# Two-layer graph attention with layer norm: the mask goes to GpSimd, the low halves of the probabilities to VectorE, keys in runs of 64, the last tile transposed by TensorE

## The diff under test

Three things change together. GpSimd multiplies the probabilities by the mask and VectorE subtracts to get `probsT_lo`, where it was the other way round; each moves to another place in its engine's order. The columns of a bank of scores are taken in runs of 64 keys instead of 32, and the transposes, the tiles of `wh` and the columns of the projection follow. The last tile of the second layer keeps its keys in natural order, is not moved by DMA, and is transposed by TensorE into PSUM, from where ScalarE and VectorE make the two halves.

```diff
--- before.py
+++ after.py
@@ -122,6 +124,9 @@
         probsT_ready = sem("probsT_ready")
         probsT_hi_ready = sem("probsT_hi_ready")
         probsT_split = sem("probsT_split")
+        last_transposed = sem("last_transposed")
+        last_hi_ready = sem("last_hi_ready")
+        last_split = sem("last_split")
         probsT_used = sem("probsT_used")
         pv_lo_ready = sem("pv_lo_ready")
         pv_rest_ready = sem("pv_rest_ready")
@@ -156,7 +161,20 @@
             return slice(2 * u * P, 2 * (u + 1) * P)
 
         def keys_of_bank(keys, k, c):
-            return keys[:, k, :].rearrange("p (m c r) -> p c m r", c=C, r=BLK)[:, c, :, :]
+            return keys[:, k, :].rearrange("p (m c r) -> p c m r", c=C, r=2 * BLK)[:, c, :, :]
+        LAST = L * T - 1
+
+        def natural(l, s):
+            return isinstance(s, int) and l * T + s == LAST
+
+
+        def keys_of_tile(keys, k, h, i, e):
+            return keys[:, k, pair_cols(4 * h + i)].rearrange("p (q e) -> p e q", e=2)[:, e, :]
+
+        def wh_part(v):
+
+            h, f, e = v // 4, v // 2 % 2, v % 2
+            return h, f, e, slice(JB * (2 * h + e) + 2 * f, JB * (2 * h + e) + 2 * f + 2)
 
         def moves_done(g):
 
@@ -213,7 +231,8 @@
                         if last:
                             store_out(2 * u + b - 4, b)
                 for s in range(T - 2, T):
-                    move_quadrants(l, s, s % 2)
+                    if not natural(l, s):
+                        move_quadrants(l, s, s % 2)
                     if last:
                         store_out(s - 4, s % 2)
                     else:
@@ -246,10 +265,16 @@
                 nc.gpsimd.tensor_tensor(yT_lo[:, b, :, :], yT[:, s, :, :], yT_hi[:, b, :, :].bitcast(F32),
                                         ALU.subtract).then_inc(yT_split, 1)
 
-            def split_probsT(l, t, j):
-                pool.wait_ge(probsT_hi_ready, C * (l * T + t) + j + 1)
-                nc.gpsimd.tensor_tensor(probsT_lo[:, j, :], probsT[:, j, :], probsT_hi[:, j, :].bitcast(F32),
-                                        ALU.subtract).then_inc(probsT_split, 1)
+            def mask(l, s, b):
+                g = l * T + s
+                pool.wait_ge(adj_loaded[b], 8 * (g - b) + 16)
+                for c in range(C):
+                    chunk = probs[:, c * BANK:(c + 1) * BANK].rearrange("p (m r) -> p m r", r=2 * BLK)
+                    allowed = adj_sb[:, b, :].rearrange("p (m c r) -> p c m r", c=C, r=2 * BLK)[:, c, :, :]
+                    if natural(l, s):
+                        allowed = adj_sb[:, b, c * BANK:(c + 1) * BANK].rearrange("p (m r) -> p m r", r=2 * BLK)
+                    pool.wait_ge(probs_ready, C * g + c + 1)
+                    nc.gpsimd.tensor_tensor(chunk, chunk, allowed, ALU.mult).then_inc(masked, 1)
 
             def add_x(l, t, b):
                 pool.wait_ge(pv_lo_ready, l * T + t + 1)
@@ -269,20 +294,16 @@
                 nc.gpsimd.tensor_tensor(inv_std[:, b:b + 1], var_eps[:, b:b + 1], minus_half[:],
                                         ALU.pow).then_inc(inv_std_ready, 1)
 
-            def step(l, s, b, split_next=True, values=True, finishing=True):
+            def step(l, s, b, split_next=True, finishing=True, scoring=True):
 
                 if split_next:
                     split_y(l, s + 1, 1 - b)
                 if finishing:
                     add_x(l, s - 3, 1 - b)
-                if values:
-                    split_probsT(l, s - 2, 0)
-                    split_probsT(l, s - 2, 1)
-                if finishing and l == L - 1:
-                    add_resid(s - 3, 1 - b)
-                if values:
-                    split_probsT(l, s - 2, 2)
-                    split_probsT(l, s - 2, 3)
+                    if l == L - 1:
+                        add_resid(s - 3, 1 - b)
+                if scoring:
+                    mask(l, s, b)
                 if finishing and l == L - 1:
                     inverse_std(s - 3, 1 - b)
 
@@ -291,14 +312,14 @@
             for l in range(L):
                 split_y(l, 0, 0)
                 for s in range(4):
-                    step(l, s, s % 2, values=s >= 2, finishing=s >= 3)
+                    step(l, s, s % 2, finishing=s >= 3)
                 with pool.Fori(2, T // 2 - 1) as u:
                     for b in range(2):
                         step(l, 2 * u + b, b)
                 step(l, T - 2, 0)
                 step(l, T - 1, 1, split_next=False)
-                step(l, T, 0, split_next=False)
-                step(l, T + 1, 1, split_next=False)
+                step(l, T, 0, split_next=False, scoring=False)
+                step(l, T + 1, 1, split_next=False, scoring=False)
                 if l < L - 1:
                     add_x(l, T - 1, 1)
                 else:
@@ -321,7 +342,8 @@
 
             def wh_round(l, v):
                 act.wait_ge(wh_ready, l * U + v + 1)
-                nc.scalar.copy(wh[:, 2 * v:2 * v + 2, 0:D], by_k(pv[:, v % 2, :])).then_inc(wh_hi_ready, 1)
+                *_, tiles = wh_part(v)
+                nc.scalar.copy(wh[:, tiles, 0:D], by_k(pv[:, v % 2, :])).then_inc(wh_hi_ready, 1)
 
             def store_y(l, n):
                 act.wait_ge(y_ready, K * (l * C + n) + 1)
@@ -362,6 +384,11 @@
                     act.wait_ge(probsT_split, C * (g - 1) + j + 1)
                 nc.scalar.copy(probsT_hi[:, j, :], probsT[:, j, :]).then_inc(probsT_hi_ready, 1)
 
+            def round_last(j):
+                act.wait_ge(last_transposed, j + 1)
+                act.wait_ge(probsT_used, C * (LAST - 1) + j + 1)
+                nc.scalar.copy(probsT_hi[:, j, :], scores[:, j, :]).then_inc(last_hi_ready, 1)
+
             def exponentials(l, s, b):
                 g = l * T + s
                 act.wait_ge(neg_max_ready, g + 1)
@@ -395,7 +422,8 @@
                         round_probsT(l, s - 2, j)
                 if scoring:
                     exponentials(l, s, b)
-                    move_last_quadrants(l, s, b)
+                    if not natural(l, s):
+                        move_last_quadrants(l, s, b)
 
             keys_round(0, 0)
             wT_round(0, 0)
@@ -436,8 +464,12 @@
                 step(l, T - 2, 0)
                 if last:
                     step(l, T - 1, 1, split_next=False)
-                    step(l, T, 0, split_next=False, scoring=False)
-                    step(l, T + 1, 1, split_next=False, scoring=False)
+                    for j in range(C):
+                        round_probsT(l, T - 2, j)
+                    scale_pv_lo(l, T - 3, 1)
+                    for j in range(C):
+                        round_last(j)
+                    scale_pv_lo(l, T - 2, 0)
                 else:
                     step(l, T - 1, 1, split_next=False, scoring=False)
                     keys_round(l + 1, 0)
@@ -479,8 +511,9 @@
 
             def wh_rest(l, v):
                 dve.wait_ge(wh_hi_ready, l * U + v + 1)
-                nc.vector.tensor_tensor(wh[:, 2 * v:2 * v + 2, D:2 * D], by_k(pv[:, v % 2, :]),
-                                        wh[:, 2 * v:2 * v + 2, 0:D].bitcast(F32),
+                *_, tiles = wh_part(v)
+                nc.vector.tensor_tensor(wh[:, tiles, D:2 * D], by_k(pv[:, v % 2, :]),
+                                        wh[:, tiles, 0:D].bitcast(F32),
                                         ALU.subtract).then_inc(wh_split, 1)
 
             def store_y(l, n):
@@ -499,15 +532,6 @@
                 dve.wait_ge(bank_max_ready, C * (l * T + s + 1))
                 nc.vector.tensor_reduce(neg_max[:, b:b + 1], bank_max[:, b, :], AX_X, ALU.max,
                                         negate=True).then_inc(neg_max_ready, 1)
-
-            def mask(l, s, b):
-                g = l * T + s
-                dve.wait_ge(adj_loaded[b], 8 * (g - b) + 16)
-                for c in range(C):
-                    chunk = probs[:, c * BANK:(c + 1) * BANK].rearrange("p (m r) -> p m r", r=BLK)
-                    allowed = adj_sb[:, b, :].rearrange("p (m c r) -> p c m r", c=C, r=BLK)[:, c, :, :]
-                    dve.wait_ge(probs_ready, C * g + c + 1)
-                    nc.vector.tensor_tensor(chunk, chunk, allowed, ALU.mult).then_inc(masked, 1)
 
             def invert_sum(l, t, b):
                 nc.vector.tensor_reduce(row_sum[:, b:b + 1], bank_sum[:, b, :], AX_X,
@@ -523,9 +547,20 @@
                     if not (isinstance(t, int) and g == 0):
                         dve.wait_ge(probsT_split, C * (g - 1) + j + 1)
                     nc.vector.transpose(
-                        probsT[:, j, :].rearrange("p (m a q) -> p a m q", m=JB, a=A),
-                        moved[:, b, :, j * P:(j + 1) * P].rearrange("p a (m r) -> p a m r", m=JB)
+                        probsT[:, j, :].rearrange("p (i a q) -> p a i q", i=JB, a=A),
+                        moved[:, b, :, (j // 2) * D:(j // 2 + 1) * D].rearrange("p a (i r e) -> p e a i r", i=JB, e=2)
```

(70 more changed lines are left out.)

## What the kernel has to compute

```python
def _gat_layer(x, W, adj):
    proj = x @ W
    Wh, Ws = jnp.split(proj, 2, axis=-1)
    scores = Wh @ Ws.T
    a = jax.nn.softmax(scores, axis=-1) * adj
    out = a @ Wh
    out = out + x
    return jax.nn.leaky_relu(out, NEG_SLOPE)      # NEG_SLOPE = 0.01

def reference(x, adj, L0_gnn_W_stack):            # (2048, 256), (2048, 2048), (2, 256, 512), all f32
    y = x
    for l in range(2):
        y = _gat_layer(y, L0_gnn_W_stack[l], adj)
    return _layernorm(x + y, axis=-1)             # eps 1e-05, no scale, no shift
```

## Baseline

| | before |
|---|---|
| median of 3 runs | 453.07 us (451.76 to 455.84) |
| the profiled execution's own time | 455.54 us |
| its span | 453.7 us |
| busy, share of the span | TensorE 95%, VectorE 76%, GpSimd 55%, ScalarE 46% |
| mean granted clock of TensorE | 0.985 |
| masks (L510, VectorE) | 128 of 814 ns on average |
| low halves of the probabilities (L251, GpSimd) | 128 of 1343 ns |
| exponentials (L371, ScalarE) | 128 of 689 ns |
| low halves of y (L246), addition of x (L256), GpSimd | 739 ns and 737 ns each |
| first mask of the last tile; end of the last instruction on the chain | 425.63 us; 451.55 us |

### Profiler output for the unedited kernel

How to read it: one execution, slowest core, us unless ns; L and a number is a source line. 1 busy time by engine, 2 the same in 40 slices (tenths; PEclk the granted TensorE clock), 3 DMA queues, 4 the chain that set the end, 5 groups by cost and what they waited for, 6 DMA issues and landing times.

```text
span 453.7 us, 7977 instructions
## 1 busy us (share of the span) xinstructions
PE 432.0 (95%) x2212; PEld 360.7 (80%) x2212; DVE 344.7 (76%) x639; ACT 207.6 (46%) x494; POOL 248.6 (55%) x250
## 2 busy tenths in 40 slices
PE   6979999999999999999998999999999999999684
PEld 6968878888888888888787877788887878788574
DVE  2544787887888777788543578998999999899963
ACT  3522454455555545454523345544545454544530
POOL 2101055555565656554640016877777777777785
PEclk9999999999999999999999999999999999999978
DMA  8400675657666666666400275767666666666421
GB/s 269 194 0 1 162 222 180 198 167 216 194 193 193 183 190 180 191 185 181 134 1 0 53 208 171 202 174 203 187 202 188 199 191 199 188 201 181 118 67 35
DMA packets 34165, 72.64 MB, mean 160 GB/s; under 512 B 9056, under 2 KB 13152, under 8 KB 30048
## 3 DMA queue, kind: packets, MB, share of 16 engines
q1 hardware_dynamic: 28000, 63.99, 47.0%
q10 hardware_dynamic: 6144, 8.40, 7.3%
HBM read 36.70 MB, written 2.10 MB: 86 GB/s over the span
## 4 chain that ended last, share of the span: by engine, by line
PE 68%; DVE 14%; POOL 6%; issue 3%; ACT 3%; ACTq 2%; DMA 2%; POOLq 0%; SPq 0%; DVEq 0%
PE pv L780 19%; PE pv L787 11%; PE scores L764 9%; PE scores L762 9%; PE scores L763 9%; DVE probs L510 5%; POOL probsT_lo L251 4%; DVE bank_max L495 4%; ACTq L384 2%; PE scores L743 2%; PE scores L745 2%; PE scores L744 2%; DMA x_all<-in_x_dram 2%; DVE wh L482 1%; PE tp L708 1%
## 5 line engine op out<-in xcount | busy, mean ns | idle before, releaser
L251 POOL TENSOR_TENSOR probsT_lo<-probsT,probsT_hi 128x512 fp32r<-128x512 f32 x128 | 168.5, 1343 | 3.1 <-ACT probsT_hi L363 3.1
L780 PE MATMUL pv<-wh,probsT_hi 128*128 128x512 f32 x496 | 137.1, 398 | 5.0 <-ACT probsT_hi L363 5.0
L371 ACT ACTIVATE probs<-scores,neg_max 128x512 f32<-128x512 f32 x128 | 86.4, 689 | 97.0 <-DVE neg_max L500 96.9
L510 DVE TENSOR_TENSOR probs<-probs,adj_sb 128x512 f32<-128x512 f32 x128 | 97.8, 814 | 18.1 <-ACT probs L371 17.8
L246 POOL TENSOR_TENSOR yT_lo<-yT,yT_hi 128x256 fp32r<-128x256 f32 x32 | 23.7, 739 | 158.5 <-ACT yT_hi L344 158.5
L780 PEld LDWEIGHTS pv<-wh,probsT_hi 128*128 128x128 f32 x496 | 87.7, 191 | 20.2 <-issue 6.2
L762 PE MATMUL scores<-keys_hi,yT_hi 128*128 128x512 f32 x256 | 102.6, 401 | 0.0
L764 PE MATMUL scores<-keys_hi,yT_lo 128*128 128x512 f32 x256 | 102.6, 401 | 0.0
L763 PE MATMUL scores<-keys_lo,yT_hi 128*128 128x512 f32 x256 | 102.3, 400 | 0.0
L787 PEld LDWEIGHTS pv<-wh,probsT_lo 128*128 128x128 f32 x512 | 77.6, 191 | 17.1 <-POOL probsT_lo L251 7.4
L495 DVE TENSOR_REDUCE bank_max<-scores 128x1 f32<-128x512 f32 x128 | 82.8, 679 | 10.7 <-PE scores L764 10.3
(11 more groups left out here) (67 smaller groups left out, 353.8 us busy)
## 6 DMA issues: line engine op xcount, KB each, us to landing
adj_sb<-in_adj_dram SPq DMA_DIRECT2D x32, 1024.0 KB, 5.2
moved<-probs SPq DMA_DIRECT2D x384, 64.0 KB, 2.0
moved<-probs ACTq DMA_DIRECT2D x128, 64.0 KB, 2.2
out_dram<-normed SPq DMA_DIRECT2D x16, 128.0 KB, 4.8
moved<-in_L_gnn_W_stack_dram SPq DMA_DIRECT2D x2, 512.0 KB, 7.2
x_all<-in_x_dram SPq DMA_DIRECT2D x2, 512.0 KB, 7.7
x_all<-in_x_dram SPq DMA_DIRECT2D x1, 768.0 KB, 9.9
x_all<-in_x_dram SPq DMA_DIRECT2D x1, 256.0 KB, 2.8
```

The lines of the kernel that those rows point to most:

```text
L251: nc.gpsimd.tensor_tensor(probsT_lo[:, j, :], probsT[:, j, :], probsT_hi[:, j, :].bitcast(F32), ALU.subtract).then_inc(probsT_split, 1)
L371: nc.scalar.activation(probs[:, c * BANK:(c + 1) * BANK], scores[:, c, :], ACT.Exp, bias=neg_max[:, b:b + 1], accum_out=bank_sum[:, b, c:c ...
L510: nc.vector.tensor_tensor(chunk, chunk, allowed, ALU.mult).then_inc(masked, 1)
L780: nc.tensor.matmul(pv[:, b, :], hi, wh[:, m, :], start=first and i == 0, stop=False)
```

## Expected

TensorE was taken to pace the steady loop, with layer two's chain exceeding its step: 453 + 15 (layer two) - 2 (absorbed) - 2 (layer one's waits) - 4 (tail) - 1 (keys) = 459 us, range 447 to 468.

## On the chip

Run time went up by 21.8%.

| | before | after |
|---|---|---|
| median | 452.91 us (4 runs) | 551.88 us (550.46 to 554.14, 4 runs) |
| ratio | 1 | 1.2178, 95% interval 1.2103 to 1.2253 |
| span of the profiled execution | 453.7 us | 552.0 us |
| busy, TensorE / VectorE / GpSimd / ScalarE | 95 / 76 / 55 / 46% | 83 / 60 / 43 / 38% |

The account below looks back on a forecast made before the run.

Parts of the forecast that it names:

- One closed chain: Layer two, each step: masks, variance sum and power, low half and x, pv_sum to neg_max, exponential, masks again; about 12.7 us.
- GpSimd's work moves from a side path into a loop: Layer two: GpSimd's masks, 5.3 us a tile, join a closed chain, adding 15 us over twelve steps, about 2 us absorbed.
- VectorE gains little: VectorE, each tile: four masks leave and four low-half subtractions of about the same cost come in.
- In layer one the chain stays near 11.1 us and just fits: Layer one: the chain lacks the 1.6 us of variance sum and power; fewer waits on GpSimd's low halves may return 2 us.
- The strongest way to the other side: GpSimd a tenth shorter or more overlap: layer two stays at TensorE's pace, 445 us; faster by over 1% had chance 0.19.
- The tail and the keys' longer runs: Last tile's first mask to the end: 26 us become 22, -4 us; keys' longer runs may give 1 us.

## Review

### Why the prediction was wrong

The forecast was 459 us, between 447 and 468, so slower by 6 us; the measured time is 551.9, slower by 99. One closed chain was followed, and a longer one was missed. That the kernel would be slower was given a chance of 0.55; it came out, but from a chain that does not set the time of the changed kernel, and so by luck.

**The main cause.** The exchange closes a ring through three queues that run in program order. ScalarE issues one quarter of the moves of each tile, and each issue waits for its mask. With the masks on GpSimd (5.03 us a tile from 0.85 us after the first exponential starts; VectorE took 2.5 to 3.7) ScalarE stands in its queue until they end, and behind that stand the rounding of y, the scaling of pv_lo and the four roundings of the probabilities. VectorE's subtractions need those roundings, and in VectorE's queue they stand ahead of pv_sum and the maxima, which need nothing of them. The maxima release the next exponentials, and those the next masks: 14.49 us in a looped step of layer one, where the whole step took 11.1 on average before; layer two's looped steps take 14.5 to 14.9. In the order of the ring these are 0.85 us from the first exponential to the first mask, 5.03 of masks, 0.82 until ScalarE has issued its last move and starts to round y, 0.67 for the rounding of y and the scaling, 0.64 for the first rounding of the probabilities, 2.97 of subtractions and 3.51 for pv_sum, the maxima and the hand-over to the next exponentials. With the exchange alone undone the kernel took 449.6 us. With the masks left on GpSimd and only ScalarE's issue moved one step later it took 493.4; with only VectorE's subtractions moved behind the maxima 526.0; with both 482.1. What is left of the loss in that last kernel stands in GpSimd's own chain, with masks of 6.1 us.

**"GpSimd's work moves from a side path into a loop": right, but it was the wrong loop.** The forecast's chain went from the last mask to GpSimd's own small operations and then to VectorE. That chain exists: with ScalarE's issue one step later and VectorE's subtractions behind the maxima, layer two ran at 12.7 us a step, the forecast's number, if with masks of 6.1 us where 5.3 were forecast and with the variance sum and the power at 0.8 us where 1.6 were; so that number was met by two errors that nearly cancel. In the changed kernel it is hidden behind the longer ring. The step that failed is the chain itself: the order of instructions was followed on GpSimd, on VectorE only from pv_sum on, and not on ScalarE, which was idle for half of the time. So the wait of ScalarE's queue for the masks and the subtractions ahead of pv_sum were put at nothing, and the step came out as 12.7 us in layer two and 11.1 in layer one instead of 14.5 and more in both. The chain of waits of the kernel before shows the link in its plainest form:

```profile
416.17 1.29 DVE probs L510 x2
417.46 0.98 ACTq L384
418.45 0.04 issue
418.49 0.87 ACTq L384
419.35 0.04 issue
419.39 0.04 ACTq L351
419.43 0.05 issue
419.48 0.48 ACT pv_lo L352
```

Mask, issue of a move, issue of a move, pv_lo (in this chain L510 is the mask and L384 ScalarE's issue; columns are start us and us): the masks released ScalarE's queue before the change too. There, with masks of 2.5 to 3.7 us and no subtractions of VectorE in it, the ring fitted into steps of 10.5 to 12.0 us.

**"VectorE gains little", as an exchange of equal costs: the cost was right, the place was left out.** The subtraction took 806 ns on average and the mask had taken 814. But the mask stood last in VectorE's step, and the subtractions stand ahead of pv_sum and the maxima and wait for ScalarE. VectorE stood idle for 130.5 us in all before them.

**"In layer one the chain stays near 11.1 us and just fits": wrong.** Layer one lost 51.5 us from its first to its last neg_max, more than the 46.7 of layer two, for the ring through ScalarE is as long in both layers, and layer one's steps were the shorter ones before.

**"The strongest way to the other side" put the doubt on the wrong side.** It weighed shorter masks and had no case for a longer ring. The collision of the two engines was not priced either. A 128x512 subtraction with both operands in SBUF took 0.68 us alone and up to 1.78 us beside GpSimd; reading one operand from PSUM it took 0.680 to 0.694 us in all 80 cases, and with that the kernel with ScalarE's issue one step later fell from 493.4 to 463.3 us. The Trainium skill, "SBUF — State Buffer", section "Who interferes with whom", says that a VectorE instruction with two SBUF inputs contends with a GpSimd instruction that reads SBUF, and that one with at most one SBUF input, outside the 2-port modes, does not; the runs agree, with the numbers just given. In the changed kernel itself the same edit gave back only 11.9 us of 99, since ScalarE's wait kept the two engines mostly apart: the four subtractions of a step took 3.05 us there, and 2.48 us with the operand from PSUM.

**The tail and the keys' longer runs: right in kind.** From the first mask of the last tile to the end the time fell from 25.9 to 23.9 us, where 22 were forecast; the granted clock was low there in both kernels (0.77 from 425 to 440 us before, 0.77 from 525 to 540 after). In the changed kernel the masks took 5.9 us (forecast 5.3), the transposes 2.0 (1.3), the two value products 12.3 (11.5) and the closing work 3.6 (4); for the last three forecasts no row was given. The products of the scores follow each other by 0.228 us in place of 0.237, which over the 768 of them is 6.9 us, where 1 us was forecast. That did not all show in the time: with the exchange undone the way from the first to the last neg_max was 2.7 us shorter in layer one and as long as before in layer two, 169.3 us. The forecast took TensorE to be the pace of layer two; there faster products bought nothing.

What stays open: with ScalarE's issue one step later and, in 20 of the 32 tiles, VectorE's operand from PSUM, 88.6 us come back, and the kernel still took 14 us more than with the exchange undone. By the starts of neg_max, 5.5 us of that are in layer one, 7.0 in layer two and 3.0 between the layers. The tiles left with both operands in SBUF are part of it; the rest was not taken apart. The kernel with only the subtractions moved, the one with both moves and the two with the operand from PSUM were each run once; the differences that are read from them are about 12 us and more, while the changed kernel's four runs lie within 4 us.

### What to carry to other kernels

Before work moves to another engine, follow one step on every queue that waits for it, the idle ones too: a DMA issue in the middle of an engine's program that waits for a semaphore is a wait for all that stands behind it, and here it held ScalarE until GpSimd's 5.03 us of masks were done. Add up each ring of one step, across the engines, and compare the longest with the pace of the bounding engine; the engines' totals did not show it here, as each was busy for a smaller share than before. If the work must move, move the waiting issue or subtraction behind what does not need it, and look at whether VectorE and GpSimd then work on two-operand instructions in SBUF at the same time.

### What the runs showed of the hardware that was not expected

- VectorE and GpSimd hold each other up on two-operand work in SBUF, by as much as 1.1 us on an instruction of 0.68. Minimum, median and maximum ns of VectorE's subtraction, instructions of one line, in the kernel with ScalarE's issue one step later:

```profile
L557 DVE TENSOR_TENSOR probsT_lo<-probsT,probsT_hi x124: 670/1218/1781, 57.3 to 471.7; 128x512 fp32r<-128x512 f32 x124
```

GpSimd's four masks took from 5.03 us, with VectorE at other work, to 6.1 us, with VectorE subtracting first. GpSimd's two 128x1 operations of the layer norm, which the forecast had sized from the kernel before, took 0.64 and 0.88 us there, with VectorE's masks beside them, and 0.19 and 0.55 us in the changed kernel, with VectorE idle:

```profile
385.08 0.19 POOL L291 TENSOR_TENSOR var_eps<-mean_var,eps 128x1 f32<-128x1 f32 x1
385.35 0.55 POOL L294 TENSOR_TENSOR inv_std<-var_eps,minus_half 128x1 f32<-128x1 f32 x1
```

- The same 128x512 product of the scores follows the one before it by 0.228 us with keys in runs of 64 and by 0.237 us in runs of 32, both at a granted clock of 1.00. In the last tile, whose keys lie in one run of 512, it is 0.227 us, no better than runs of 64.
